# Normalisation scales of four steps in one go, residuals added one iteration later, in the last part of a Mamba and mixture-of-experts kernel

**Trace summary.** How to read it: one execution, slowest core, us unless ns; L and a number is a source line. 1 busy time by engine, 2 the same in 40 slices (tenths; PEclk the granted TensorE clock), 3 DMA queues, 4 the chain that set the end, 5 groups by cost and what they waited for, 6 DMA issues and landing times. The chain is left out here.

```text
span 1331.5 us, 27702 instructions
## 1 busy us (share of the span) xinstructions
PE 1197.6 (90%) x8452; PEld 1064.3 (80%) x8452; DVE 953.6 (72%) x3214; ACT 904.3 (68%) x2013; POOL 928.8 (70%) x1153
## 2 busy tenths in 40 slices
PE   1899999999999999999999999479989989898960
PEld 1778888888888888888888887379989889898960
DVE  3688989998998998989989987354344443443784
ACT  2688888888888888888888887325344443434553
POOL 1478877777777777777777777346666676673586
PEclk9799999999999999999999999689999999999985
DMA  3801011011011011011011010156767667664565
GB/s 123 296 5 33 29 34 51 28 39 44 28 39 43 28 39 43 28 47 35 28 47 35 20 33 28 56 156 173 178 149 178 170 160 181 155 163 101 185 226 166
DMA packets 113928, 119.91 MB, mean 90 GB/s; under 512 B 20881, under 2 KB 100049, under 8 KB 113873
## 3 DMA queue, kind: packets, MB, share of 16 engines
q1 hardware_dynamic: 99536, 96.16, 22.5%
q0 software_dynamic: 14336, 23.08, 9.2%
HBM read 70.63 MB, written 48.56 MB: 90 GB/s over the span
## 5 line engine op out<-in xcount | busy, mean ns | idle before, releaser
L1102 POOL TENSOR_TENSOR mamba_arena<-mamba_arena 128x512 f32<-128x512 f32 (+2 forms) x384 | 379.3, 998 | 157.2 <-DVE mamba_arena L864 124.2
L864 DVE TENSOR_TENSOR mamba_arena<-bank,mamba_arena 128x512 f32<-128x512 f32 (+2 forms) x352 | 167.8, 489 | 34.1 <-POOL mamba_arena L1102 13.5
L502 PE MATMUL bank<-identity,mamba_arena 128*128 128x128 f32 x704 | 112.6, 280 | 29.2 <-ACT mamba_arena L715 26.7
L502 PEld LDWEIGHTS bank<-identity,mamba_arena 128*128 128x128 f32 x704 | 85.4, 146 | 55.8 <-ACT mamba_arena L715 28.4
L1463 PE MATMUL bank<-xt_hi,wsgu_hi 128*128 128x256 f32 x384 | 113.9, 297 | 7.9 <-DVE xt_lo L1839 2.7
L1463 PE MATMUL bank<-xt_lo,wsgu_hi 128*128 128x256 f32 x384 | 109.1, 284 | 0.0
L1463 PE MATMUL bank<-xt_hi,wsgu_lo 128*128 128x256 f32 x384 | 108.9, 284 | 0.0
L711 ACT ACTIVATE mamba_arena<-bank 128x512 f32<-128x512 f32 x192 | 100.4, 540 | 12.4 <-PE bank L502 8.0
L1463 PEld LDWEIGHTS bank<-xt_hi,wsgu_hi 128*128 128x128 f32 x384 | 73.4, 191 | 10.1 <-DVE xt_lo L1839 3.5
L864 DVE TENSOR_TENSOR mamba_arena<-bank_s,mamba_arena 128x1024 f32<-128x1024 f32 x64 | 78.2, 1221 | 3.5 <-ACT bank_s L725 1.8
L715 ACT ACTIVATE mamba_arena<-x_all,mamba_arena 128x256 f32 (+1 forms) x128 | 69.4, 594 | 12.0 <-DVE mamba_arena L864 12.0
(11 more groups left out here) (382 smaller groups left out, 4362.7 us busy)
## 6 DMA issues: line engine op xcount, KB each, us to landing
experts_arena<-in_egu SPq DMA_DIRECT2D x64, 256.0 KB, 3.8
routed_sum<-zeros SPq DMA_DIRECT2D x1, 8320.0 KB, 29.2
x_all<-in_x SPq DMA_DIRECT2D x32, 256.0 KB, 2.6
token_table<-mamba_arena SPq DMA_DIRECT2D x64, 128.0 KB, 1.7
normed_transposed<-mamba_arena SPq DMA_DIRECT2D x32, 256.0 KB, 2.0
experts_arena<-normed_transposed SPq DMA_DIRECT2D x32, 256.0 KB, 3.5
experts_arena<-in_edown SPq DMA_DIRECT2D x64, 128.0 KB, 2.6
experts_arena<-routed_sum SPq DMA_DIRECT2D x32, 256.0 KB, 3.6
```

Source lines behind the costliest of these rows:

```text
L502: return nc.tensor.transpose(out, in_, identity[:, :])
L864: return nc.vector.tensor_tensor(out, a, b, op)
L1102: return nc.gpsimd.tensor_tensor(out, a, b, op)
```

**Old kernel.**

- median of three runs: 1333.52 us (1331.32 to 1335.63)
- profiled execution: time, span: 1333.52 us, 1331.5 us
- last scatter-add issued: 1224.74 us
- means of iteration 0 are ready: 1245.3 us
- GpSimd's last residual add ends: 1325.44 us
- busy over the whole span: TensorE 90%, VectorE 72%, ScalarE 68%, GpSimd 70%

**Reference program.**

```python
x = x + _layernorm(_L0_attn_ref(_layernorm(x, axis=-1), ...), axis=-1)
x = x + _layernorm(_L0_ffn_ref(_layernorm(x, axis=-1), ...), axis=-1)
# in _L0_ffn_ref
gu = x @ shared_gate_up_w
shared = _silu(gu[:, :Is]) * gu[:, Is:] @ shared_down_w
shared = shared * jax.nn.sigmoid(x @ shared_gate_w)
...
return (y + shared).reshape(B, S, H)
# in _layernorm
return (x - m) / jnp.sqrt(v + eps)
```

**Change tried.** GpSimd makes the scales of all four steps of iteration n in one go, and now the shifts too; only then does it add the residuals of iteration n-1, so the loop has nine turns. `f_sums` has three buffers in turn, the third in the memory of `act_s`. VectorE no longer makes shifts, and its loop ends one turn sooner. In SyncE's loop the loads of the steps n+16 and of `later_shared` stand ahead of all four stores, and the store of step n+23 comes last as before; the stores of one turn are still those of iteration n-1, which GpSimd now finishes one turn of its own later. ScalarE waits once for the shifts instead of twice. `f_sum[:, v]` becomes `f_now`, and the waits for a free buffer become one iteration older on VectorE and GpSimd.

```diff
-        f_sum = view(2, 4, NB, DM)
+        f_sums = [view(4, NB, DM) for _ in range(2)]
...
+        f_sums.append(act_s[:, :, :, :].rearrange("p v c t -> p (v c t)").rearrange("p (s b d) -> p s b d", s=4, b=NB))
...
# SyncE
                         load_sums(0, n + 25, routed_loaded0)
+                        eng.wait_ge(f_added2, n + 1)
+                        load_later(n + 1)
+                        load_sums(2, n + 17, routed_loaded2)
                     if n > 0:
                         eng.wait_ge(f_ready1, n)
                         store(2 * n - 2, out_stored1)
...
                         store(2 * n - 1, out_stored3)
                         eng.wait_ge(f_ready2, n)
                         store(n + 15, out_stored2)
-                    if n < 7:
-                        eng.wait_ge(f_added2, n + 1)
-                        load_later(n + 1)
-                        load_sums(2, n + 17, routed_loaded2)
-                    if n > 0:
                         eng.wait_ge(f_ready0, n)
                         store(n + 23, out_stored0)
...
# ScalarE (the other three steps alike; the wait for f_shift0 goes)
-                        eng.wait_ge(f_shift123, n)
+                        f_now = f_sums[(n - 1) % 3]
+                        eng.wait_ge(f_shift, n)
...
# VectorE (the other sums alike)
-                        if n > 1:
-                            eng.wait_ge(f_ready0, n - 1)
+                        if n > 2:
+                            eng.wait_ge(f_ready0, n - 2)
...
-                    if 0 < n:
-                        eng.wait_ge(f_scale123, n)
-                        nc.vector.scalar_tensor_tensor(fshift[:, u, 1:4], fmv[:, u, 1:4, :, 0], -1.0, frs[:, u, 1:4], ALU.mult, ALU.mult).then_inc(f_shift123, 1)
-                        eng.wait_ge(f_scale0, n)
-                        nc.vector.scalar_tensor_tensor(fshift[:, u, 0], fmv[:, u, 0, :, 0], -1.0, frs[:, u, 0], ALU.mult, ALU.mult).then_inc(f_shift0, 1)
...
+                        nc.vector.tensor_tensor(f_now[:, 2], routed[:, 2], later_shared, ALU.add).then_inc(f_added2, 1)
                         if n > 1:
+                            eng.wait_ge(f_shift, n - 1)
...
# GpSimd
+                def scale_and_shift(n):
+                    v = n % 2
+                    eng.wait_ge(f_mean, n + 1)
+                    eng.nop(nofuse=True)
+                    nc.gpsimd.tensor_scalar(fve[:, v], fmv[:, v, :, :, 1], EPS, None, ALU.add).then_inc(f_var, 1)
+                    nc.gpsimd.tensor_scalar(fshift[:, v], fmv[:, v, :, :, 0], -1.0, None, ALU.mult).then_inc(f_var, 1)
+                    eng.wait_ge(f_var, 2 * n + 2)
+                    nc.gpsimd.tensor_tensor(frs[:, v], fve[:, v], minus_half[:, :].unsqueeze(1).broadcast_to([P, 4, NB]), ALU.pow).then_inc(f_scale, 1)
+                    eng.wait_ge(f_scale, n + 1)
+                    nc.gpsimd.tensor_tensor(fshift[:, v], fshift[:, v], frs[:, v], ALU.mult).then_inc(f_shift, 1)
+
+                def add_residual(n):
+                    f_now = f_sums[n % 3]
+                    for k, step, normed, ready in ((1, 2 * n, f_normed1, f_ready1), (3, 2 * n + 1, f_normed3, f_ready3),
+                                                   (2, n + 16, f_normed2, f_ready2), (0, n + 24, f_normed0, f_ready0)):
+                        eng.wait_ge(normed, n + 1)
+                        x_now = of_step(x_all, step)
+                        nc.gpsimd.tensor_tensor(x_now, x_now, f_now[:, k], ALU.add).then_inc(ready, 1)
...
-                for n in range(8):
...
-                    nc.gpsimd.tensor_tensor(x_now, x_now, f_sum[:, v, 0], ALU.add).then_inc(f_ready0, 1)
+                for n in range(9):
+                    if n < 8:
+                        scale_and_shift(n)
+                    if n > 0:
+                        add_residual(n - 1)
                     if n + 2 < 8 - LEAD:
                         stored_sums(n + 2)
```

More of the change, by code:

```diff
@@ L1299, in build @@
         f_stats0, f_stats1, f_stats2, f_stats3 = sem("f_stats0"), sem("f_stats1"), sem("f_stats2"), sem("f_stats3")
[L1300 to L1303, removed]
+        f_mean, f_var, f_scale, f_shift = sem("f_mean"), sem("f_var"), sem("f_scale"), sem("f_shift")
         f_normed0, f_normed1, f_normed2, f_normed3 = sem("f_normed0"), sem("f_normed1"), sem("f_normed2"), sem("f_normed3")
@@ L1733, in _ @@
                         v = (n - 1) % 2
-                        eng.wait_ge(f_shift123, n)
+                        f_now = f_sums[(n - 1) % 3]
+                        eng.wait_ge(f_shift, n)
                         for b in range(NB):
-                            last = nc.scalar.activation(f_sum[:, v, 1, b, :], f_sum[:, v, 1, b, :], ACT.Identity, bias=fshift[:, v, 1, b:b + 1], scale=frs[:, v, 1, b:b + 1])
+                            last = nc.scalar.activation(f_now[:, 1, b, :], f_now[:, 1, b, :], ACT.Identity, bias=fshift[:, v, 1, b:b + 1], scale=frs[:, v, 1, b:b + 1])
                         last.then_inc(f_normed1, 1)
@@ L1740, in _ @@
                         for b in range(NB):
-                            last = nc.scalar.activation(f_sum[:, v, 3, b, :], f_sum[:, v, 3, b, :], ACT.Identity, bias=fshift[:, v, 3, b:b + 1], scale=frs[:, v, 3, b:b + 1])
+                            last = nc.scalar.activation(f_now[:, 3, b, :], f_now[:, 3, b, :], ACT.Identity, bias=fshift[:, v, 3, b:b + 1], scale=frs[:, v, 3, b:b + 1])
                         last.then_inc(f_normed3, 1)
@@ L1750, in _ @@
                         for b in range(NB):
-                            last = nc.scalar.activation(f_sum[:, v, 2, b, :], f_sum[:, v, 2, b, :], ACT.Identity, bias=fshift[:, v, 2, b:b + 1], scale=frs[:, v, 2, b:b + 1])
+                            last = nc.scalar.activation(f_now[:, 2, b, :], f_now[:, 2, b, :], ACT.Identity, bias=fshift[:, v, 2, b:b + 1], scale=frs[:, v, 2, b:b + 1])
                         last.then_inc(f_normed2, 1)
@@ L1754, in _ @@
                         v = (n - 1) % 2
-                        eng.wait_ge(f_shift0, n)
                         for b in range(NB):
-                            last = nc.scalar.activation(f_sum[:, v, 0, b, :], f_sum[:, v, 0, b, :], ACT.Identity, bias=fshift[:, v, 0, b:b + 1], scale=frs[:, v, 0, b:b + 1])
+                            last = nc.scalar.activation(f_now[:, 0, b, :], f_now[:, 0, b, :], ACT.Identity, bias=fshift[:, v, 0, b:b + 1], scale=frs[:, v, 0, b:b + 1])
                         last.then_inc(f_normed0, 1)
@@ L1916, in _ @@
                 split_tile(0)
-                for n in range(-LEAD, 9):
-                    t, v, u = n + LEAD, n % 2, (n - 1) % 2
+                for n in range(-LEAD, 8):
+                    t, v, f_now = n + LEAD, n % 2, f_sums[n % 3]
                     if t + 1 < 8:
@@ L1924, in _ @@
                         eng.wait_ge(m_down_done1, n + 9)
-                        if n > 1:
-                            eng.wait_ge(f_ready0, n - 1)
+                        if n > 2:
+                            eng.wait_ge(f_ready0, n - 2)
                         for b in range(NB):
-                            last = nc.vector.scalar_tensor_tensor(f_sum[:, v, 0, b, :], bank[OUT[n % 4]][:, b * DM:(b + 1) * DM], shared_tanh[:, b, 24 + n:25 + n],
+                            last = nc.vector.scalar_tensor_tensor(f_now[:, 0, b, :], bank[OUT[n % 4]][:, b * DM:(b + 1) * DM], shared_tanh[:, b, 24 + n:25 + n],
                                                                   routed[:, 0, b, :], ALU.mult, ALU.add)
@@ L1932, in _ @@
                             eng.wait_ge(routed_loaded1, 16 * n + 16)
-                            if n > 1:
-                                eng.wait_ge(f_ready1, n - 1)
-                            nc.vector.tensor_tensor(f_sum[:, v, 1], routed[:, 1], shared[:, :, 2 * n, :], ALU.add).then_inc(f_added1, 1)
+                            if n > 2:
+                                eng.wait_ge(f_ready1, n - 2)
+                            nc.vector.tensor_tensor(f_now[:, 1], routed[:, 1], shared[:, :, 2 * n, :], ALU.add).then_inc(f_added1, 1)
                         eng.wait_ge(f_added1, n + 1)
                         for b in range(NB):
-                            last = nc.vector.bn_stats(fst[:, v, 1, b, :], f_sum[:, v, 1, b, :])
+                            last = nc.vector.bn_stats(fst[:, v, 1, b, :], f_now[:, 1, b, :])
                         last.then_inc(f_stats1, 1)
@@ L1947, in _ @@
                         for b in range(NB):
-                            last = nc.vector.bn_stats(fst[:, v, 0, b, :], f_sum[:, v, 0, b, :])
+                            last = nc.vector.bn_stats(fst[:, v, 0, b, :], f_now[:, 0, b, :])
                         last.then_inc(f_stats0, 1)
-                    if 0 < n:
-                        eng.wait_ge(f_scale123, n)
-                        nc.vector.scalar_tensor_tensor(fshift[:, u, 1:4], fmv[:, u, 1:4, :, 0], -1.0, frs[:, u, 1:4], ALU.mult, ALU.mult).then_inc(f_shift123, 1)
```

(35 more changed lines are left out.)

**Effect.** The kernel now needs 0.72% more time.

The changed kernel took 1342.76 us (median of 7 runs, 1338.98 to 1350.16) against 1333.85 us for the kernel before (7 runs, 1331.32 to 1335.81). The ratio is 1.0072, with a 95% interval from 1.0048 to 1.0095, so the change costs about 9.6 us (0.0072 x 1333.85; the two medians lie 8.9 us apart). Forecast were 4.5 us (1338 against 1333.5). The profiled execution has a span of 1343.1 us, against 1331.5 us. In the timings of the experiments one of 19 executions of the kernel before took 2407 us, and the ratios leave it out.

What follows compares the result with a forecast made beforehand. GpSimd was taken to set the pace after the matmuls, with late loads holding two iterations at about 19 us; its end moves from 1325.4 to near 1329.4, about 4 us more, so 1338 us, between 1331 and 1343.

Steps and rivals of the forecast that it cites:

- the time from GpSimd's end to VectorE's start: Between GpSimd's adds and VectorE's pass: a store and two loads issued, about 0.5 us each, then 3.6 us to land.
- late loads behind late stores: SyncE's queue, last part: sums of iteration n+2 asked for only after GpSimd's scales n and adds n-1; 9.5 us an iteration.
- what the change saves on GpSimd: GpSimd, last part: 1.41 us idle behind ScalarE goes; scales and shifts about 2.8 us; an iteration could take 7.3 us.
- GpSimd's own sums wait: Earlier in the last part: GpSimd's sums of iterations 3 and 4 wait for the same late loads; no size given.
- the second round of adds: End of GpSimd's work: two rounds of adds, 4.3 us each, behind 2.8 us of scales, ending near 1329.4.
- the adds: GpSimd's residual adds in the last part: about 4.5 us an iteration.
- the other side: Late loads land before VectorE needs them: 1.41 us saved in each of seven iterations, about 1328 us; faster given 0.12.

**Why the prediction was right in its direction and too small.**

**The cause is the order of SyncE's queue.** The changed kernel takes 1342.76 us, ratio 1.0072 to the kernel before. With one difference, that SyncE issues each iteration's four stores one turn later, when their results are long finished, it takes 1322.41 us, ratio 0.9931. SyncE issues loads and stores in one order. The change has GpSimd finish the results of iteration n-1 only after it has made the scales of iteration n, so the stores ahead of the loads for n+2 are ready one iteration later, and the loads with them. The routed sums have single buffers, and no load runs further ahead. The kernel before took, with nothing changed but that its stores wait one iteration longer and the next loads stand behind them, 1354.15 us, 22 us more; there the late sums also hold up VectorE's shifts, which the change moved to GpSimd, so only the direction can be compared. The changed kernel with the adds put back behind the scales of their own iteration took 1331.79 us, ratio 1.0000.

**The step that failed** is the time from GpSimd's end to VectorE's start. It was put at 5.1 us and measured 7.3 and 6.3 us. The mechanism (late loads behind late stores) was right; this term of its sum was too small. The parts follow one by one.

**Right, with a size a little off: what the change saves on GpSimd.** It was said that the 1.41 us of waiting for ScalarE go, that the scales and shifts take 2.8 us with 1.7 us for the power of eight, and that an iteration could take 7.3 us. Measured are 2.6 us (1305.26 to 1307.87), 1.67 us and, with the stores out of the way, 7.8 to 8.5 us against 9.24. The rest of the way is the adds, which take 5.1 to 5.8 us there and not 4.5. The saving is real, and the changed kernel loses it all to waiting. The waits of its engines from 1240 us on (engine and line, what it waited for, us in total, times, longest):

```profile
POOL experts_arena L2096 <- DVE experts_arena L2001: 22.2, 4, 7.0
...
DVE experts_arena L1924 <- DMA experts_arena<-routed_sum: 14.0, 4, 7.0
...
POOL experts_arena L2086 <- DMA experts_arena<-routed_sum: 7.9, 2, 4.0
DVE act_s L1924 <- DMA experts_arena<-routed_sum: 6.3, 1, 6.3
```

The 22.2 us of the first line hold 7.0 us for the first means. In the kernel before VectorE had no wait for a routed sum in this stretch that the profile shows; GpSimd waited 13.4 us for ScalarE and 6.2 us for the first means.

The Trainium skill, "Perfetto Trace Analysis", section "Optimization Strategy", advises to take the engine one wants to speed up, find its gaps and see which semaphore ends them, so as to make those dependencies start sooner. The trace agrees on the way of reading, and adds that the gap that one closes (1.41 us behind ScalarE) may be replaced by a longer one of the same engine (5.4 to 6.7 us behind VectorE).

**Right: GpSimd's own sums wait, and the second round of adds.** It was said that GpSimd's sums of iterations 3 and 4 wait for the same late loads; it waited 4.0 and 3.9 us there. It was said that two rounds of adds stand at the end; they take 8.41 us, and with one of them moved into the idle time ahead of the last scales the ratio fell from 1.0072 to 1.0041 (1336.80 us), 4.1 us less.

**Wrong: the time from GpSimd's end to VectorE's start.** The prediction put it at three issues of 0.5 us and 3.6 us of landing, 5.1 us. It measured 7.3 us (1291.66 to 1298.94) and 6.3 us (1313.00 to 1319.28). That is 3.4 us too little in sum. The 3.6 us was a median of loads that were issued at moments spread over an iteration. In the changed kernel four stores and five loads, 256 KB each, are issued within 7.1 us (1287.48 to 1294.63), and the load that VectorE needs is the third of the five. The DMA engines from 1291.5 to 1299.5 (busy share in 40 slices of 0.2 us, then the whole 8 us):

```profile
DMA  9992049999569999999889789898789999999998
...
DMA packets 2331, 2.38 MB, mean 297 GB/s; under 512 B 140, under 2 KB 2203, under 8 KB 2331
...
q1 hardware_dynamic: 2331, 2.38, 94.0%
```

They are 94% busy there and 89% behind the next burst (1312.5 to 1320), against 75% from 1300 to 1308 in the kernel before. The landings on the chain are 5.7 and 4.7 us. With the needed load put first of the five, VectorE started 3.6 us after GpSimd's end, so its place in the burst is what makes the size. How much of it the stores take and how much the other loads is not shown.

The Trainium skill, "DMA: Bandwidth & Descriptors", section "Issuing engines are not separate DMA queues", says that DMAs started by the scalar, sync or gpsimd engine run on the same 16 DMA engines and interleave with each other. The trace agrees in so far as SyncE's loads that share a burst land later, 4.7 to 5.7 us against 3.6; an issue from another engine was not tried.

**Wrong by less: the adds.** They were put at 4.5 us for four and took 4.7, 5.5 and 5.2 us in three rounds on the chain, 1.8 us more in sum. Four took about 4.7 us in the kernel before already (1312.48 to 1317.12). One add takes 1.09 us alone and up to 1.54 us beside VectorE's adds of the same shape, as these rows of the kernel before show:

```profile
1303.41 1.47 DVE L1975 TENSOR_TENSOR experts_arena<-experts_arena 128x512 f32<-128x512 f32 x1
...
1304.28 1.54 POOL L2117 TENSOR_TENSOR x_all<-x_all,experts_arena 128x512 f32<-128x512 f32 x1
```

With the wait gone, more of GpSimd's adds fall beside VectorE's. From VectorE's end of iteration 0 to GpSimd's last add 84.1 us were forecast (1245.3 to 1329.4) and 89.3 measured (1247.67 to 1336.95), 5.2 us more. The 3.4 and 1.8 us come to the same 5.2, but that is in part chance: another round of adds (4.2), the scales (2.6) and the two rounds at the end (8.4) were each 0.2 to 0.3 us shorter than forecast, and the early iterations, for which the prediction gave no sum of its own, must have taken that much longer.

**What did not happen: the other side.** If the late loads had landed in time, 1328 us was forecast, 5.5 us below the kernel before. With the stores moved out of the way the kernel took 1322.41 us, beside 1331.83 us for the kernel before on that chip, 9.4 us less. The forecast of that side was right in sign and about 4 us too small. It counted seven waits of 1.41 us for ScalarE, 9.9 us; the kernel before has eight of them, 13.4 us in sum, the first of 3.61 us.

**What to carry to other kernels.**

When work is delayed by an iteration to take a wait out of one engine, look at every queue that carries its results: what stands behind them in the same program order is delayed with them. Here the order of the queue alone (stores of the iteration before last instead of the last) makes the difference between 9.6 us lost and 9.2 us gained. And a median time to land holds for transfers spread as they were measured; where a change collects them into a burst, take the place of the needed one in it into account.

**What the hardware showed beyond that.**

The profiled execution of the change was 2.8 us late at GpSimd's first scales. Of these 0.9 us were there at TensorE's first matmul of the last part (1214.62 against 1213.77 us). TensorE's granted clock was 0.61 between 1216 and 1220 us of the changed kernel's trace, a mean between full speed (2.4 GHz) and its lower level (1.2 GHz), and its matmuls took 0.41 us instead of 0.28; before that TensorE had been idle 2.17 us for its first tile of the last part. The kernel before has the same 2.17 us of idle time there and a granted clock of 1.00. Between 1212 and 1216 us the variant that loads the needed sums first had 0.57 and the one with the adds in the same iteration 0.74; the other three had 1.00 from 1200 to 1224 us. All of them had 2.17 to 2.29 us of idle time ahead of that first tile. So the dip comes and goes between executions of kernels whose TensorE work is the same there. The first 96 matmuls behind that idle time took 13.17 us on the chain of the changed kernel and 11.67 us in the kernel before, so the dip makes 1.5 us of the 2.8; why it comes stays open.
